# A bias matmul over all 128 partitions, and three of k's four columns computed inside the attention's first batches

### What does this kernel compute?

```python
# layer 0
bias = jnp.full((n, n), NEG).at[diag, diag].set(0.0).at[dst, src].set(edge_weight)
q, k, v = jnp.split(x @ Wqkv.T + bqkv, 3, axis=-1)
attn = softmax(einsum('hnd,hmd->hnm', q, k) / sqrt(HEAD_DIM) + bias)
h = layer_norm(x + einsum('hnm,hmd->hnd', attn, v) @ Wo.T + bo, g1, beta1)
h = layer_norm(h + (h @ W1.T + b1), g2, beta2)
# layer 1: relu(segment_sum over edges (with self loops) of (x @ W)[src] * norm, + b)
# layer 2: x @ self_W + self_b + mean over edges of (x @ rel_W[type] + rel_b[type])[src],
#          layer norm, gelu(x1 @ W1 + b1) @ W2 + b2, layer norm
# layer 3: attention over edges (q, k, v = h @ Wq, h @ Wk, h @ Wv), o = a @ Wo, layer norm,
#          relu(x @ W1 + b1) @ W2 + b2, layer norm
x = layer_norm(x + layer(x))      # around each of the four layers
```

### What was edited?

The bias matmul contracts over all 128 partitions with a mask that is one on the bias's two rows and zero elsewhere. Of k only column 0 is computed ahead of the attention, in both attentions; columns 1 to 3 come at the end of its batches 0 to 2, with their parts made by ScalarE and VectorE there. In layer 0 v so comes ahead of these columns, half of VectorE's sum of counts goes into batch 1, and the order in which counts are unpacked is changed. The building of the masks, the copy of the identity and the bias rows go from the early counting stage to just ahead of v's bias. On GpSimd the low parts of q's and v's weights go between the scatters, those of o's and f's into the attention and layer 1's behind a later norm. The last two chunks of the second sweep run bank by bank.

```diff
-        ones = sb("ones", [P, P], F32R)
+        masks = sb("masks", [P, 4, P], F32R)
...
+LOWS_AT = {**{6 + 4 * f: (0, [f]) for f in range(K)}, **{22 + 8 * f: (2, [f]) for f in range(K)}}
...
-            low(0, behind=RING + 1 + K)
             pool.wait_ge(s["bias_cleared"], 16)
             for c in range(CHUNKS):
+                if c in LOWS_AT:
+                    low(*LOWS_AT[c])
...
-            low(2)
             cast(3)
-            low(3)
-            cast(4)
-            cast(5)
-            scale_rows(0, 0, None, {4 + 3 * j: (n, [f]) for j, (n, f) in enumerate((n, f) for n in (4, 5) for f in range(K))})
+            scale_rows(0, 0, None, {6 + 3 * j: (n, [f]) for j, (n, f) in enumerate((n, f) for n in (3, 4) for f in range(K))}, {11: 4, 14: 5})
...
             cast(6)
+            pool.wait_ge(normed[2], T)
+            low(5)
             cast(7)
-            pool.wait_ge(normed[2], T)
             low(6)
...
-                row = slice(32 * n, 32 * n + 2)
-                pe.matmul(ps(name)[:], ones[row, :], add2[row, :], start=True, stop=False)
+                pe.matmul(ps(name)[:], masks[:, n, :], add2[:], start=True, stop=False)
...
+                    for slot in range(RING - 2):
+                        chunk(c + slot, before + c + slot + 1, w, slot, names, False)
+                    pe.wait_ge(s["hot_ready"], before + c + RING)
+                    for n, name in enumerate(names):
+                        i, kind = n % T, n // T
+                        for slot in range(RING - 2, RING):
+                            mm = pe.matmul(ps(name)[:], hot[:, slot, 0, i * P:(i + 1) * P], hot[:, slot, 1 + kind, :],
+                                           start=False, stop=slot == RING - 1, skip_group_check=True)
+                        finish(mm, name)
...
+            def key_column(name, w, f):
+
+                begin((name, f))
+                finish(product((name, f), w_tile(w, f), t_tile()), (name, f))
...
-            def attention(a, base):
+            def attention(a, base, keys, w):
...
+                    if b < K - 1:
+                        key_column(keys, w, b + 1)
                     quarters = [(p, j) for p in range(HEADS // 2) for j in range(T) if min(2 * p + 3 + j // 2, BATCHES + 1) == b]
...
-            columns("k0", 1, lambda i: pe.wait_ge(s["k_low"], K))
+            pe.wait_ge(s["k_low"], K)
+            key_column("k0", 1, 0)
             rows("v0", 2, lambda i: None)
             pe.wait_ge(s["ld_ident"], 16)
-            attention(0, 0)
+            attention(0, 0, "k0", 1)
...
             columns("q3", 16, lambda i: None)
-            columns("k3", 17, lambda i: None)
-            attention(3, ITEMS)
+            w_ready(17)
+            key_column("k3", 17, 0)
+            attention(3, ITEMS, "k3", 17)
...
+            def build_masks():
+
+                link(dve.tensor_scalar(masks[:].rearrange("p a n -> p (a n)"), iota[:, 0:4 * P], 0.0, None, ALU.mult))
+                for n in range(4):
+                    rows_ = slice(32 * n, 32 * n + 2)
+                    dve.tensor_scalar(masks[rows_, n, :], iota[rows_, 0:P], 0.0, 1.0, ALU.mult, ALU.add).then_inc(s["masks_ready"], 1)
...
+            for b in (6, 7):
+                new_rest(b)
+                both_sums(b)
+            build_masks()
+            dve.wait_ge(s["ld_ident"], 16)
+            link(dve.tensor_reduce(second[:], ident[:, 1::32], AX_X, ALU.add))
+            link(dve.tensor_scalar(second[:], second[:], -1.0, None, ALU.mult))
+            link(dve.tensor_copy(ident_r[:], ident[:]))
+            dve.wait_ge(s["ld_bias"], 64)
+            bias_rows(rows[:], slice(0, P), 0)
             dve.wait_ge(ld_par[0], 16)
-            dve.wait_ge(s["unpacked"], 16)
-            call_sum(1)
...
+                    if b < K - 1:
+                        inverse_of(4 * b + 3)
+                        key_low(b + 1)
...
+            def first_keys_low(f):
+
+                if f == 2:
+                    dve.wait_ge(s["unpacked"], 16)
+                    call_sum(1)
+                first_key_low(f)
+
+            attention(0, 0, first_keys_low)
```

More of the change, by code:

```diff
@@ L87, in psum_plan @@
     tiles("q0", 0)
-    tiles("k0", 4)
+    for f in range(K):
+        use(("k0", f), 7 if f else 4)
     tiles("v0", 0)
@@ L108, in psum_plan @@
     tiles("q3", 0)
-    tiles("k3", 4)
+    for f in range(K):
+        use(("k3", f), 7 if f else 4)
     attention(3)
@@ L171, in build @@
         dup = sb("dup", [P, CHUNKS], F32)
-        high_pair = sb("high_pair", [P, CHUNKS], F32)
+        digit = sb("digit", [P, CHUNKS], F32)
         pair_dst = sb("pair_dst", [P, CHUNKS], F32)
-        digit = sb("digit", [P, CHUNKS], F32)
         cell_at = sb("cell_at", [P, CHUNKS], U32)
@@ L236, in build @@
             "th_ready", "const_ready", "call_summed", "counts_back", "log_in", "log_ready", "root", "dinv",
-            "bias3_ready", "cph_ready", "cpl_ready", "rowh_ready", "rowl_ready", "counth_ready", "countl_ready",
+            "bias3_ready", "masks_ready", "cph_ready", "cpl_ready", "rowh_ready", "rowl_ready", "counth_ready", "countl_ready",
             "msg_added", "msgh_ready", "msgl_ready", "msg_used", "hidh_ready", "hidl_ready", "end_normed", "stored")}
@@ L321, in _ @@
             for q in range(8, len(QUARTERS)):
-                if q == QUARTERS.index((6, 3)):
+                if q == QUARTERS.index((5, 2)):
                     eng.wait_ge(s["cph_ready"], T)
@@ L359, in cast, with low @@
                 pool.dma_start(wh[n % WSLOTS][:, 0:ks, 0:width], weights[name].rearrange("(k p) d -> p k d", p=P)).then_inc(s[f"cast{n % 2}"], 16)
-            def low(n, parts=None, behind=None):
+            def low(n, parts=None):
                 _, ks, width = WEIGHTS[n]
@@ L370, in low @@
                         pool.wait_ge(s["w_high"], q + 1)
-                    if behind is not None:
-                        pool.wait_ge(s["hot_ready"], behind + k)
                     pool.tensor_tensor(wl[n % WSLOTS][:, k, 0:width], wraw[:, q % 3, 0:width], wh[n % WSLOTS][:, k, 0:width],
@@ L380, in _, with scale_rows @@
             pool.memset(rows[:], 0.0).then_inc(s["rows_clear"], 1)
-            def scale_rows(a, base, mask, work):
+            def scale_rows(a, base, mask, work, asked):
                 for m in range(ITEMS):
@@ L390, in scale_rows @@
                         low(*work[m])
+                    if m in asked:
+                        cast(asked[m])
             def next_residual(a, slot):
@@ L462, in _ @@
             cast(19)
-            cast(20)
             scale_rows(3, ITEMS, lambda i: deg[:, 4, i:i + 1],
-                       {4 + 3 * j: (n, [f]) for j, (n, f) in enumerate([(19, 0), (19, 1), (19, 2), (19, 3), (20, 0), (20, 1)])})
+                       {4 + 3 * j: (n, [f]) for j, (n, f) in enumerate([(19, 0), (19, 1), (19, 2), (19, 3), (20, 0), (20, 1)])}, {11: 20})
             pool.wait_ge(ld_par[1], 48)
@@ L552, in sweep @@
                         chunk(None, b * RING + (before + slot + 1), w, slot, names, False)
-                for slot in range(RING):
-                    c = (blocks - 1) * RING + slot
-                    chunk(c, before + c + 1, w, slot, names, slot == RING - 1)
+                c = (blocks - 1) * RING
+                if w == 1:
+                    for slot in range(RING):
+                        chunk(c + slot, before + c + slot + 1, w, slot, names, slot == RING - 1)
+                else:
+                    for slot in range(RING - 2):
[7 more added lines that the diff above has]
+                        finish(mm, name)
             def columns(name, w, ready, ks=K, n=K):
-                if w != W["w0_k"]:
-                    w_ready(w)
+                w_ready(w)
                 ready(0)
@@ L643, in _ @@
             columns("q0", 0, lambda i: pe.wait_ge(s["x_low"], K))
-            columns("k0", 1, lambda i: pe.wait_ge(s["k_low"], K))
+            pe.wait_ge(s["k_low"], K)
+            key_column("k0", 1, 0)
             rows("v0", 2, lambda i: None)
             pe.wait_ge(s["ld_ident"], 16)
-            attention(0, 0)
+            attention(0, 0, "k0", 1)
             pe.wait_ge(s["add2_ready"], 2)
+            pe.wait_ge(s["masks_ready"], 4)
             w_ready(3)
@@ L846, in normalise, with attention @@
                 act.wait_ge(normed[L], i + 1)
-            def attention(a, base):
+            def attention(a, base, key_high):
                 def exponent(m):
@@ L878, in attention @@
                         exponent(4 * b + 3)
+                    if b < K - 1:
+                        key_high(b + 1)
                 for p in range(2, HEADS // 2):
@@ L921, in _ @@
                     nearest(packed[:, 4 * pair + i, :], pair, counts0[:, pair, 1, i, :])
+            weight_high(7)
             act.wait_ge(s["unpacked"], 8)
@@ L930, in _, with first_key_high @@
```

(90 more changed lines are left out.)

### Where does the old version spend its time?

How to read it: one execution, slowest core, us unless ns; L and a number is a source line. 1 busy time by engine, 2 the same in 40 slices (tenths; PEclk the granted TensorE clock), 3 DMA queues, 4 the chain that set the end, 5 groups by cost and what they waited for, 6 DMA issues and landing times.

```text
span 558.0 us, 7895 instructions
## 1 busy us (share of the span) xinstructions
PE 522.4 (94%) x2540; PEld 351.1 (63%) x2540; DVE 393.0 (70%) x965; ACT 229.3 (41%) x479; POOL 267.6 (48%) x258
## 2 busy tenths in 40 slices
PE   7999999999898999998899999998999998899982
PEld 2334444445785555876777888887877786554671
DVE  5999799999988786766655853646327635775657
ACT  2130260006406785566341233234634225785546
POOL 4657766778646774004441551443241644867000
PEclk9999999999999999999999999999999999999997
DMA  5970000000474220424653554212362853100001
GB/s 191 368 243 1 2 0 1 0 0 2 158 255 134 69 64 2 109 62 134 190 158 86 155 166 128 81 50 66 121 182 75 245 171 103 49 2 1 0 2 75
DMA packets 30170, 54.39 MB, mean 97 GB/s; under 512 B 4962, under 2 KB 6446, under 8 KB 29624
## 3 DMA queue, kind: packets, MB, share of 16 engines
q1 hardware_dynamic: 17212, 29.50, 17.3%
q0 software_dynamic: 11696, 18.91, 11.7%
q10 hardware_dynamic: 1228, 5.54, 2.7%
HBM read 51.78 MB, written 2.17 MB: 97 GB/s over the span
## 4 chain that ended last, share of the span: by engine, by line
PE 71%; DVE 14%; ACT 7%; issue 3%; DMA 3%; SPq 1%; POOL 1%; DVEq 0%; ACTq 0%; POOLq 0%
PE bank L537 17%; PE bank L514 10%; PE bank L516 10%; PE bank L515 10%; PE bank L632 5%; PE bank L619 3%; PE bank L709 3%; PE bank L711 3%; PE bank L710 3%; PE bank L610 2%; ACT sp L853 2%; DMA keyb<-edge_keys 2%; DVE counts L1276 2%; PE bank L584 1%; PE bank L485 1%
## 5 line engine op out<-in xcount | busy, mean ns | idle before, releaser
L373 POOL TENSOR_TENSOR wl<-wraw,wh 128x512 fp32r<-128x512 f32 (+1 forms) x78 | 103.0, 1337 | 95.0 <-DMA wh<-w 16.4
L537 PE MATMUL bank<-hot 128*128 128x512 bf16 x544 | 120.4, 383 | 4.0 <-DVE hot L1182 4.0
L537 PEld LDWEIGHTS bank<-hot 128*128 128x128 bf16 x544 | 53.2, 99 | 71.4 <-DVE hot L1182 7.6
L416 POOL DMA_INDIRECT edge_bias<-ewn,cell_at x68 | 77.4, 1138 | 32.9 <-DVE cell_at L1176 15.3
L514 PE MATMUL bank<-wh,tl 128*128 128x512 f32 x176 | 70.7, 402 | 0.1
L516 PE MATMUL bank<-wh,th 128*128 128x512 f32 x176 | 68.8, 391 | 0.0
L515 PE MATMUL bank<-wl,th 128*128 128x512 f32 x176 | 68.7, 390 | 0.0
L1182 DVE TENSOR_SCALAR hot<-iota,pair_dst,digit 128x1024 bf16<-128x1024 f16 x68 | 44.1, 649 | 0.0
L853 ACT ACTIVATE sp<-sp,peak 128x512 f32<-128x512 f32 x44 | 31.8, 722 | 23.2 <-DVE peak L1322 23.0
L1163 DVE SCALAR_TENSOR_TENSOR eq<-keyb,key,later 128x384 f16<-128x384 f16 (+1 forms) x68 | 40.9, 622 | 0.0
L514 PEld LDWEIGHTS bank<-wh,tl 128*128 128x128 f32 x176 | 33.0, 188 | 10.6 <-issue 4.2
(11 more groups left out here) (210 smaller groups left out, 1063.2 us busy)
## 6 DMA issues: line engine op xcount, KB each, us to landing
wraw<-w SPq DMA_DIRECT2D x26, 256.0 KB, 2.6
wh<-w POOLq DMA_DIRECT2D x6, 1024.0 KB, 5.7
keyb<-edge_keys ACTq DMA_DIRECT2D x4, 1088.0 KB, 11.6
wh<-w_rel POOLq DMA_DIRECT2D x4, 1024.0 KB, 6.1
wraw<-w_rel SPq DMA_DIRECT2D x16, 256.0 KB, 2.7
wraw<-w_qkv SPq DMA_DIRECT2D x8, 256.0 KB, 5.4
wh<-w_o POOLq DMA_DIRECT2D x2, 1024.0 KB, 5.6
wraw<-w_o SPq DMA_DIRECT2D x8, 256.0 KB, 3.7
```

Of the source, the lines that this page charges most:

```text
L373: pool.tensor_tensor(wl[n % WSLOTS][:, k, 0:width], wraw[:, q % 3, 0:width], wh[n % WSLOTS][:, k, 0:width], ALU.subtract).then_inc(s["w_lo ...
L416: pool.indirect_dma_start(out=bias_dram, out_offset=bass.IndirectOffsetOnAxis(ap=cell_at[:, c:c + 1], axis=0), in_=ewn[:, c:c + 1], in_off ...
L537: mm = pe.matmul(ps(name)[:], hot[:, slot, 0, i * P:(i + 1) * P], hot[:, slot, 1 + kind, :], start=False, stop=last, skip_group_check=True)
```

### How fast was the old version?

| | |
|---|---|
| median of 3 executions (lowest, highest) | 564.73 us (561.86, 566.53) |
| the profiled execution: its own time | 559.76 us |
| its span | 558.0 us |
| busy: PE, DVE, ACT, POOL | 522.4, 393.0, 229.3, 267.6 us |
| chain that ended last: PE, DVE, ACT | 71%, 14%, 7% |
| PE idle ahead of the counting matmuls (line 537) | 4.0 us |
| granted clock of TensorE | 0.993 of full speed |

### Did it help?

Faster: a run takes 1.5% less time than it did.

| | before | after |
|---|---|---|
| median of 6 executions (lowest, highest) | 564.87 us (561.86, 567.71) | 555.42 us (552.3, 559.5) |
| the profiled execution: its own time | 559.76 us | 557.99 us |
| its span | 558.0 us | 556.2 us |
| busy: PE, DVE, ACT, POOL | 522.4, 393.0, 229.3, 267.6 us | 516.1, 391.5, 229.7, 267.8 us |
| PE idle ahead of the counting matmuls | 4.0 us | 3.5 us |

The ratio is 0.9849, with an interval of 0.9815 to 0.9883: 8.5 us faster. The two profiled executions lie only 1.8 us apart, as the one of before is quicker than any of its six timed ones and the one after slower than most, and one trace further down (GpSimd's low parts put back) is of a slow execution, 569.68 us where that kernel's median is 561.53. So the traces tell where time moved, and the timed executions how much.

A forecast was written before the change was run, and what follows sets the result against it. TensorE was taken to set the pace nearly everywhere, busy 522.4 of 558.0 us. Gains of 6 (waits), 5.5 (bias) and 1 us (counting), less 0.5, sum to 12 us: 552.5 us predicted, range 545.5 to 559.5.

The forecast's parts named there:

- The bias: Bias matmuls: each of 20 costs 0.38 us too much, 7.6 us in all; 5.5 us counted as gain.
- The waits: Around both attentions: TensorE's 8.6 us of waits for ScalarE and VectorE, filled by k's columns and earlier unpacking; 6 us won.
- The counting: Early counting: TensorE idles 4.0 us; moving VectorE's and GpSimd's work out of that stretch should give 1 us.
- The hold-up of VectorE: A GpSimd subtraction can hold VectorE up, as where one operation took 4.78 us; no separate size given.
- The late weight of layer 1: Layer 1's weight: its low part now comes late and may take back 0.5 us.
- The other side: Low parts among scatters starve counting sweeps, first attention becomes VectorE-bound: gains lost, about 567 us; slower had chance 0.05.

### Why was the prediction right, and where it was not?

The prediction was 552.5 us with a range of 545.5 to 559.5, by a sum of 12 us: 5.5 for the bias, 6 for waits, 1 for the counting, less 0.5. Measured were 555.42 us and 8.5 us by the ratio. The direction and the two main sources were right; the bias was sized too high, the counting too low, and two costs in layer 0, the sum of counts and the lower clock, had no price.

**The main cause.** Three parts of the change pay, and one costs. Each of the three was undone alone in the changed kernel: with the bias over two partitions again 4.1 us were lost (alone on the kernel before the new bias gained 3.3), with k's columns in front of layer 3's attention again 3.7 us, and with GpSimd's subtractions out of the scatters, and ScalarE's high part of a quarter of v's weight at its old place, 5.6 us. Each of these rests on two ratios whose intervals reach 1.6 to 2.0 us to either side. Together they are 13.4 us, more than the 8.5 measured. What costs is layer 0: from q's first column to o's first tile TensorE took 84.70 us before and 90.01 after, 87.6 in two more traces with the same code there, since half of the sum of counts now stands in its second batch; with the sum moved behind the attention the stretch took 83.24 us. That this makes up the balance is a comparison of single traces and not shown by a run of its own. It also means that layer 0's columns only win back part of what the sum of counts costs: with the columns of both layers in front, but the sum left in the second batch, the kernel was at 0.9948 of before, as slow as with the bias alone (0.9942), though q began 5.7 us earlier than there (130.33 against 136.05 us), and TensorE waited 4.71 us in that batch.

**The bias: mechanism right, 5.5 us mis-sized.** The prediction read 0.38 us lost per tile and 7.6 us for 20 tiles, and let 5.5 of it reach the end. The spacing of o's tiles did fall by 0.42 us, from 3.37 to 2.95. Four stretches of the two traces show where tiles won less: from o's first tile to layer 1's first product 2.5 us (eight tiles), across layer 2's four self tiles 0.4 us, from layer 2's last four tiles to layer 3's q 0.6 us, and from the last four tiles to the end 0.6 us where they started every 1.6 us instead of every 2.0. The sum is 4.1 us, the value of the run with the bias undone. The last tiles' matmuls end sooner, but the norms on VectorE and ScalarE that follow set the end. The Trainium skill, in "TensorEngine Tiling (Array Packing)", section Tiling Modes, Key Properties, says that changing the tiling mode drains TensorE. The trace agrees as far as it goes, though no row names the mode: from the matmul ahead of one over two partitions to it, to the next and to the one behind, the starts were 0.31, 0.43 and 0.34 us apart, around the same matmul over 128 partitions 0.23.

**The waits: 6 us of 8.6, near as a number by luck.** The prediction let k's columns fill TensorE's waits for ScalarE's copies, for VectorE's maxima and for the unpacking of counts, and said that the first attention would win less than the second. With all columns in front again the kernel lost 5.6 us, but not by these steps. Layer 3 went as forecast: from its first scores to o's first tile TensorE took 50.57 us before and 55.32 after with 8.2 us of columns in it (36 matmuls), so 3.4 us were won there, 1.7 of them lost again ahead of the attention. Layer 0 lost: the same stretch took 49.99 us before, and 53.4 to 55.9 in three traces after, without the 8.2 us of its columns. The sum of counts and the column's low part kept VectorE from the next maxima, TensorE stood for 3.6 to 3.7 us in each of the three, and its clock fell to 1.2 GHz, so that the column's matmuls started every 0.43 us. The prediction had no term for the clock, and named the sum of counts without a price. In the list of waits those for the maxima (2.2 us) and for the unpacking (2.4 us) went, as said; the wait for ScalarE's copies, which was to shrink, grew from 4.0 to 7.7 us, and 1.7 us for v came new.

**Moving the sum of counts further back did not help.** With both halves behind the attention the stall and the low clock in the batches went and o's first tile began at 214.37 us instead of 218.5 to 221.0, and yet the time was 554.99 us against 555.42: the sum stood then in front of the last result's low part, TensorE waited 2.21 us for it, the clock fell there instead (0.50 between 220 and 222 us), and the stretch from o to layer 1 grew by 4.0 us.

**The counting: 1 us, too small.** The prediction counted on 1 us of TensorE's 4.0 us of waits in the counting. In the two profiled executions these waits only went from 4.0 to 3.5 us, though q began 2.2 us sooner. But that trace of before, of 559.76 us, stands against a median of 564.87. With the bias alone changed, so with the subtractions still outside the scatters, a trace of 561.39 us (median 561.35) has 8.3 us of waits there, and q began at 136.05 us. In the five traces with the subtractions among the scatters the waits were 3.0 to 4.1 us and q began at 130.33 to 131.23. With the subtractions, and ScalarE's one high part, put back the kernel lost 5.6 us; its trace, of 569.68 us against a median of 561.53, has 10.5 us of waits in the counting (q at 141.58) and another of 3.09 us for the low part of v's weight. So the move pays in the counting and in v's earlier weight; how the 5.6 us divide at the median, and why the one-hot chunks come late, is not shown.

**The hold-up of VectorE** is not shown to have cost much. In the kernel before, three subtractions, 143.02 to 146.82 us, stretched one operation of VectorE from 0.68 to 4.78 us just ahead of q's and k's low parts, and TensorE then waited 1.54 us for the unpacking. After the change none was beside it and it took 0.68 us. But with k's columns in front and the subtractions among the scatters TensorE waited 2.36 us at that place without any hold-up, and with the subtractions put back, the unpacking in its new order, no operation beside them took more than 1.08 us, while the 5.6 us were lost all the same. The Trainium skill, in "SBUF — State Buffer", section Who interferes with whom, says that a VectorE instruction with two inputs in SBUF contends with a GpSimd instruction that reads SBUF, and that issue order decides who blocks. The trace agrees with the first: the stretched operation adds two tiles of SBUF and the subtractions read two. On the second it differs as far as its starts can be trusted: VectorE's operation began at 142.59 us, 0.43 us ahead of the first subtraction, and was held up all the same.

**The late weight of layer 1: 0.5 us, right for the wait alone.** From layer 1's first product to its second the stretch grew from 13.76 to 14.83 us, 1.1 us, of which 0.57 us is a wait for GpSimd's low part and some 0.3 are longer waits for VectorE's low rows.

**The other side** was that the subtractions among the scatters starve the counting and that the first attention becomes bound by VectorE, at 567 us. The first half did not come: the counting ended earlier (q began at 130.99 instead of 133.20). The second half did come in one batch, and is part of why 8.5 and not 12 us were won.

### What carries over to other kernels?

A small bias matmul over a few partitions cost more here than a full one in a stream of full ones; pad the contraction with a mask, but count only the tiles behind which TensorE itself goes on, not those that a norm follows. Work that fills TensorE's waits is worth what the engines beside it can still keep up with: look at what the filler adds to VectorE's and ScalarE's queues ahead of the next batch. When undoing one part takes the whole gain with it, look at what else of the change is left in: here the sum of counts stayed where only the columns had covered it. And a stage that looks alike in two traces can still have changed: look at it in every trace there is.

### What did the runs show of the hardware that was not expected?

At the start of layer 0's attention TensorE waited for v three times, about 1.1, 0.3 and 0.35 us, in four traces with the same code there. In that of the changed kernel the clock then fell to 0.50 (161 to 163 us); with the bias undone, with layer 3's columns in front and with the sum of counts moved it stayed at 1.00 up to 173 us and beyond. Around the end of a single wait of 3.6 to 4.7 us in the second batch the clock fell to 0.50 in each of these four traces: the changed kernel, the bias undone, layer 3's columns in front, and the columns of both layers in front. The changed kernel's six executions had a mean granted clock of 0.982 to 0.993, and their times run with it by and large, from 559.5 us at 0.982 to 552.3 us at 0.993.
